# Quantising the input of the second FFN product on three engines instead of one

**Trace summary.** How to read it: one execution, slowest core, us unless ns; L and a number is a source line. 1 busy time by engine, 2 the same in 40 slices (tenths; PEclk the granted TensorE clock), 3 DMA queues, 4 the chain that set the end, 5 groups by cost and what they waited for, 6 DMA issues and landing times.

```text
span 3094.9 us, 40856 instructions; the slowest of 8 cores (3052.8 to 3094.9 us)
## 1 busy us (share of the span) xinstructions
PE 2519.6 (81%) x14000; PEld 1253.6 (41%) x14000; DVE 1988.4 (64%) x2502; ACT 1599.0 (52%) x2019; POOL 294.1 (10%) x189
## 2 busy tenths in 40 slices
PE   0277888888888885747667999999999995789998
PEld 0143444444444442423333444444444442334444
DVE  2576676766666675744765677777777757963343
ACT  0123666666666665753335666666666652224322
POOL 0000000000000000000111222122221220000000
PEclk9988999999999998878876999999999997999999
DMA  9935666866596668795215666767666654354663
GB/s 185 199 114 116 161 169 178 194 169 171 153 211 164 158 168 194 181 200 179 89 68 180 212 227 224 229 225 238 227 225 228 226 188 134 109 169 158 204 191 122
DMA packets 152459, 552.23 MB, mean 178 GB/s; under 512 B 16944, under 2 KB 24752, under 8 KB 145600
## 3 DMA queue, kind: packets, MB, share of 16 engines
q1 hardware_dynamic: 136128, 465.73, 46.2%
q0 software_dynamic: 16128, 83.89, 16.7%
HBM read 612.71 MB, written 20.74 MB: 205 GB/s over the span
## 4 chain that ended last, share of the span: by engine, by line
PE 57%; DVE 21%; DMA 9%; issue 7%; ACT 2%; another core or an unknown queue 1%; SPq 1%; DVEq 1%; POOL 0%; ACTq 0%; POOLq 0%
PE PA L1251 15%; PE PC L1251 7%; PE PB L1251 7%; PE PC L1108 6%; PE PC L1115 6%; DMA absr<-w 4%; DVE nm L648 4%; PE PA L1288 3%; PE PC L1130 2%; DVE qt L835 2%; PE PA L1168 2%; PE PA L1227 2%; PE PB L1178 2%; DMA wrg<-wmr 2%; PE PC L1288 2%
## 5 line engine op out<-in xcount | busy, mean ns | idle before, releaser
L768 DVE TENSOR_SCALAR tern<-wld 128x1024 bf16<-128x1024 f32 x384 | 372.5, 994 | 433.3 <-ACT wld L1041 320.0
L1041 ACT ACTIVATE wld<-wld,cst,rws 128x1024 f32<-128x1024 f32 x384 | 463.7, 1232 | 357.7 <-DMA wld<-w 356.3
L1251 PE MATMUL PA<-q,tern 128*128 128x512 bf16 x2048 | 456.1, 384 | 4.6 <-DVE tern L772 4.6
L977 ACT ACTIVATE pex<-PA,nm 128x2048 bf16<-128x2048 f32 x128 | 251.8, 1967 | 289.5 <-DVE nm L651 272.5
L1115 PE MATMUL PC<-h_sb,wrg 128*128 128x512 bf16 x1536 | 355.1, 385 | 27.1 <-DVE ksb L579 25.8
L648 DVE TENSOR_REDUCE nm<-PA 128x1 f32<-128x2048 f32 x128 | 292.5, 2285 | 107.3 <-PE PA L1168 107.3
L1251 PEld LDWEIGHTS PA<-q,tern 128*128 128x128 bf16 x2048 | 202.7, 99 | 252.8 <-issue 28.3
L963 ACT ACTIVATE absr<-absr 128x1024 f32<-128x1024 f32 x256 | 268.1, 1055 | 61.9 <-DMA absr<-w 61.5
L1288 PE MATMUL PA<-tern,hff 128*128 128x512 bf16 x1024 | 241.0, 390 | 50.1 <-DVE hff L838 42.3
L467 POOL TENSOR_TENSOR sqacc<-sqacc,ubuf 128x1024 f32<-128x1024 f32 x64 | 195.2, 3050 | 735.7 <-ACT ubuf L1050 735.7
L1108 PE MATMUL PC<-wvb,h_sb 128*128 128x512 bf16 x1024 | 229.4, 379 | 23.3 <-DVE qsb L579 16.8
(11 more groups left out here) (188 smaller groups left out, 3171.8 us busy)
## 6 DMA issues: line engine op xcount, KB each, us to landing
wld<-w SPq DMA_DIRECT2D x512, 512.0 KB, 5.1
absr<-w SPq DMA_DIRECT2D x256, 512.0 KB, 5.2
wrg<-wmr POOLq DMA_DIRECT2D x64, 512.0 KB, 11.5
mring<-wmc POOLq DMA_DIRECT2D x8, 2048.0 KB, 50.1
xrg<-x SPq DMA_DIRECT2D x16, 1024.0 KB, 8.2
wvb<-wv POOLq DMA_DIRECT2D x4, 2048.0 KB, 19.1
wrg<-wk POOLq DMA_DIRECT2D x16, 512.0 KB, 6.7
wrg<-wq POOLq DMA_DIRECT2D x16, 512.0 KB, 10.6
```

What stands on the lines that cost most here:

```text
L768: e.tensor_scalar(out=part(tn, hf, 1024), in0=part(wld, ring_of(tau, hf) % 4, 1024), scalar1=MAGIC, scalar2=-1.0, op0=ALU.subtract, op1=AL ...
L977: e.activation(out=part(pex, u % 2, 2048), in_=PA[:, :], func=AF.Exp, bias=nm[:, 4 + u % 4:5 + u % 4], scale=SCALE_S, accum_out=lsum[:, u ...
L1041: e.activation(out=part(wld, n % 4, 1024), in_=part(wld, n % 4, 1024), func=AF.Identity, scale=rws[:, col:col + 1], bias=cst[:, 2:3]).then ...
L1251: i = e.matmul(part(us[f % 2], th, 512), part(tn, kc, 128), q12[:, kc * OWN + th * 512:kc * OWN + (th + 1) * 512], start=(kc == 0), stop=( ...
```

**Old kernel.**

| what | value |
|---|---|
| timed runs | 3075.19 and 3338.47 us, median 3206.83 us |
| profiled execution, its own time | 3096.48 us |
| its span on the slowest core | 3094.9 us (cores 3052.8 to 3094.9) |
| busy over the span | PE 2519.6 us (81%), DVE 1988.4 (64%), ACT 1599.0 (52%), POOL 294.1 (10%) |
| second product, PE waiting before L1288 on PA | 50.1 us, of which on `hff` L838 42.3 and on `tern` L772 7.8 |
| 2640 to 2680 us (40 us) | DVE busy 37.77, PE 29.31, ACT 9.93, POOL 0.00 |
| 2920 to 2960 us (40 us) | PE busy 40.00, DVE 10.61, ACT 14.88, POOL 0.00 |

**Computes.**

```python
def activation_quant(x):
    scale = 127.0 / jnp.clip(jnp.max(jnp.abs(x), axis=-1, keepdims=True), EPS, None)
    return jnp.clip(jnp.round(x * scale), -128, 127) / scale

def weight_quant(w):
    scale = 1.0 / jnp.clip(jnp.mean(jnp.abs(w)), EPS, None)
    return jnp.clip(jnp.round(w * scale), -1, 1) / scale

def bitlinear(x, w):
    xn = rmsnorm(x)
    xq = xn + jax.lax.stop_gradient(activation_quant(xn) - xn)
    wq = w + jax.lax.stop_gradient(weight_quant(w) - w)
    return jnp.einsum('bsi,oi->bso', xq, wq)
...
h = silu(bitlinear(x, w1)) * bitlinear(x, w2)
return bitlinear(h, w3)        # x + gb * (this) is the output
```

**Modification.** In the first 16 steps the quantisation of an `hff` block becomes three operations: VectorE multiplies by `sbc` into one of four f32 buffers, ScalarE adds MAGIC in place, GpSimd subtracts MAGIC and writes `hff`. The last step of `make_tern` (the minimum with 1) for w3 tiles 2 to 17 goes from VectorE to GpSimd. The load of the gate vector `gbb` moves from before the first w3 tile to behind the fifth. In the last block of loop one, VectorE and ScalarE take w3 tile 0 only after the `ubuf` multiply and the Silu, and tile 1 after the last gate multiply.

```diff
-    qt3 = sb("qt3", [128, 2 * 1024], F32, 137)
+    qt3 = [sb("qt3%d" % i, [128, 1024], F32, kb) for i, kb in enumerate((137, 141, 153, 181))]
...
         for tau in range(128):
             load_tile(tau)
-        e.wait_ge(pe_f, 256)
-        e.wait_ge(row_st, 64 * 4)
-        e.dma_start(out=gbb[:, :], in_=row_d[3:4, :].broadcast_to((128, D))).then_inc(gb_ld, 16)
...
         for j in range(64):
             load_tile(128 + j)
             if j == 4:
+                e.wait_ge(pe_f, 256)
+                e.wait_ge(row_st, 64 * 4)
+                e.dma_start(out=gbb[:, :],
+                            in_=row_d[3:4, :].broadcast_to((128, D))).then_inc(gb_ld, 16)
                 e.wait_ge(pe_bd, 3)
...
+        for j in range(16):          # gpsimd_program, at its end
+            for k3 in range(4 * j, 4 * j + 4):
+                e.wait_ge(a_q3, k3 + 1)
+                e.tensor_scalar_add(out=part(hff, k3, OWN), in0=qt3[k3 % 4][:, :],
+                                    scalar1=-MAGIC).then_inc(p_q3)
+            e.wait_ge(v_t, 2 * (130 + j) + 2)
+            tn = part(tern, (130 + j) % 3, 2048)
+            e.tensor_scalar_min(out=tn, in0=tn, scalar1=1.0).then_inc(p_tern)
...
+            if 130 <= tau < 146:     # make_tern
+                return
             e.wait_ge(v_t, 2 * tau + 2)
             e.tensor_scalar_min(out=tn, in0=tn, scalar1=1.0).then_inc(v_tern)
...
-            make_tern(2 * f + 2)
+            if f < NFC - 1:
+                make_tern(2 * f + 2)
             e.wait_ge(pe_f, 4 * f + 2)
             if f:
                 e.wait_ge(p_sq, f)
             e.tensor_tensor(out=ubuf[:, :], in0=U1[f % 2], in1=du1[:, :],
                             op=ALU.mult).then_inc(v_u1)
-            make_tern(2 * f + 3)
+            make_tern(2 * f + 3 if f < NFC - 1 else 128)
         gate_mult(NFC - 1)
...
+        make_tern(129)
         e.wait_ge(pe_bd, 2)
         e.tensor_copy(out=sbc[:, :], in_=PA[:, 1024:2048]).then_inc(v_bd)
...
         def quant3(k3):
-            e.tensor_tensor(out=part(qt3, k3 % 2, 1024), in0=part(hff, k3, OWN), in1=sbc[:, :],
+            if k3 == 3:
+                e.wait_ge(pe_bd, 3)
+            elif k3 >= 4:
+                e.wait_ge(p_q3, k3 - 3)
+            e.tensor_tensor(out=qt3[k3 % 4][:, :], in0=part(hff, k3, OWN), in1=sbc[:, :],
                             op=ALU.mult).then_inc(v_qt)
-            e.wait_ge(v_qt, k3 + 1)
-            e.tensor_scalar(out=part(hff, k3, OWN), in0=part(qt3, k3 % 2, 1024), scalar1=MAGIC,
-                            scalar2=MAGIC, op0=ALU.add, op1=ALU.subtract).then_inc(v_q3)
...
-            if j == 1:
-                out_scale2()
             if j + 2 < 64:
                 make_tern(128 + j + 2)
+            if j == 2:
+                out_scale2()
...
         for f in range(NFC):         # scalar_program
             if f:
                 square_h(f - 1)
-            round_w(2 * f + 2)
+            if f < NFC - 1:
+                round_w(2 * f + 2)
             e.wait_ge(v_u1, f + 1)
             e.activation(out=ubuf[:, :], in_=ubuf[:, :], func=AF.Silu).then_inc(a_su)
-            round_w(2 * f + 3)
+            round_w(2 * f + 3 if f < NFC - 1 else 128)
         square_h(NFC - 1)
-        round_w(130)
-        round_w(131)
-        e.wait_ge(v_bd, 9)
-        e.activation(out=ms, in_=ms, func=AF.Sqrt, bias=cst[:, 1:2]).then_inc(a_bd)
-        for tau in range(132, 192):
-            round_w(tau)
+        round_w(129)
+        for j in range(62):
+            if j < 16:
+                for k3 in range(4 * j, 4 * j + 4):
+                    e.wait_ge(v_qt, k3 + 1)
+                    e.activation(out=qt3[k3 % 4][:, :], in_=qt3[k3 % 4][:, :], func=AF.Identity,
+                                 bias=cst[:, 2:3]).then_inc(a_q3)
+            if j == 1:
+                e.wait_ge(v_bd, 9)
+                e.activation(out=ms, in_=ms, func=AF.Sqrt, bias=cst[:, 1:2]).then_inc(a_bd)
+            round_w(130 + j)
...
-            e.wait_ge(v_tern, 128 + j + 1)     # tensor_program
+            if 2 <= j < 18:
+                e.wait_ge(p_tern, j - 1)
+            else:
+                e.wait_ge(v_tern, 128 + j + 1 - (16 if j >= 18 else 0))
             if dgq == 0:
-                e.wait_ge(v_q3, 4 * g + 4)
+                e.wait_ge(p_q3, 4 * g + 4)
```

More of the change, by code:

```diff
@@ L228, in build @@
     v_t, v_tern, v_u1, v_h, v_mx = sem("v_t"), sem("v_tern"), sem("v_u1"), sem("v_h"), sem("v_mx")
-    v_bd, v_qt, v_q3, v_acc, v_out = sem("v_bd"), sem("v_qt"), sem("v_q3"), sem("v_acc"), sem("v_out")
+    v_bd, v_qt, v_acc, v_out = sem("v_bd"), sem("v_qt"), sem("v_acc"), sem("v_out")
+    a_q3, p_q3, p_tern = sem("a_q3"), sem("p_q3"), sem("p_tern")
     a_rope, a_silu, a_std, a_ln, a_exp = (
@@ L862, in finish @@
             dgq, tt = m // 8, m % 8
+            if m == 0:
+                e.wait_ge(p_q3, NFC)
             e.wait_ge(pe_acc, m + 1)
```

**Effect.** The edit cost 3.2% of the run time.

The changed kernel takes 1.0323 times the time of the kernel before (95% interval 1.0276 to 1.037): 3.23% of 3082.22 us, the median before over ten runs, is about 100 us more. The median after, 3207.67 us over eleven runs, includes executions with one die at a lower clock, which the ratio leaves out. The profiled execution took 3197.43 us, its span 3195.9 us (before 3094.9).

The account below looks back on a forecast made before the run. The prediction took VectorE and GpSimd as excluding each other in the second FFN product's first sixteen steps: 43 us lost, 16 us gained from the earlier start, +27 us on about 3085 us, so 3112 us, range 3035 to 3190.

Parts of the forecast that it names:

- the direction: Whole kernel: forecast on the slow side, +27 us on about 3085 us; within 2% had chance 0.65.
- the earlier start: Before the second FFN product: reordered w3 work removes a wait of about 19 us before the last gate multiply; gain 16 us.
- the loss of over 2%: Whole kernel: slower by over 2%, chance 0.27.
- The strongest way to the other side: First sixteen steps: scalings share nothing with GpSimd, a step falls to about 7.5 us, saving 36 us; kernel 3033 us.
- GpSimd's operations: Each of the sixteen steps: four subtractions at 1.1 us and a minimum at 2.1 us, 6.5 us a step.
- the case of twice its estimate: Sixteen steps: GpSimd operations of twice the estimate would add another 104 us.
- adding the two engines' times: Sixteen steps: engines exclude each other, 5.9 + 6.5 = 12.4 us a step, 2.7 us more than now, losing 43 us.
- The evidence from loop one: Beside a 3.07 us GpSimd addition a rounding pair took 3.19 us instead of 1.30, read as engines not overlapping there.

**Why the prediction had the direction and missed the size.**

The main cause: GpSimd became the pace-setter of the second product's first sixteen steps. One step gives it four subtractions of 1024 elements and one minimum over 2048, which took 11.79 and 5.36 us, 17.1 us together and without a gap; VectorE alone had needed 9.74 us for its whole step. With VectorE's four scalings left out a step still took 17.0 us, so the time is GpSimd's own and not waiting for VectorE. Sixteen steps of 7.4 us more are 118 us; the earlier start gives back 19, and the kernel became about 100 us (3.23%) slower.

**The direction was right, in part by luck.** The prediction put its forecast on the slow side, at +27 us, and gave the loss of over 2% that came a chance of 0.27. It reached the slow side by adding VectorE's 5.9 us and an estimated 6.5 us of GpSimd's to a step of 12.4. One of these terms was far too small and the adding was wrong, and the two errors pull in opposite directions: with the measured 16.4 us for GpSimd the same sum forecasts about +185 us, and with the estimated 6.5 us and engines that overlap as they did here, GpSimd would not have set the step at all and the change might have gained (both cases are worked out, not run). The strongest way to the other side, a step of about 7.5 us because the scalings and GpSimd share nothing, did not happen: TensorE could start a step only every 17.1 us.

**The earlier start was right.** The prediction took 16 us from it. With that part alone the kernel took 0.9938 of the time before (0.9914 to 0.9962), 19 us less (12 to 27), and the broadcast scale was ready 12 us after the gate products' end instead of 32. The cause was the one read from the chain: the last gate multiply had sat in program order behind a w3 tile whose load was only issued after the products ended.

**The term that was mis-sized: GpSimd's operations.** The prediction estimated 1.1 us for a subtraction and 2.1 us for the minimum, 6.5 us a step, from a memset of 1024 elements in 962 ns. A memset only writes. With VectorE all but idle (busy 4.89 of 40 us, its scalings left out) the subtraction took 2770 ns in the median and the minimum 5.36 us, so 16.4 us a step, two and a half times the estimate. The remaining 0.7 us of the 17.1 are subtractions that overlap VectorE's operations. The nearer row was one that the prediction itself used for another purpose, GpSimd's addition in loop one, 3.07 us for 1024 elements: it has two inputs and not one, but it reads and writes, and 3 us for each subtraction would have been near. The prediction even carried the case of twice its estimate, at another 104 us, but only as a tail; added to its +27 us that is already above its range.

The Trainium skill's GPSIMD Engine Reference, section "Engine selection", calls GpSimd's one-input operations roughly line-rate. Read as one element a cycle in each partition, at the 1.2 GHz of its section "Specifications", that would be an estimate of 0.85 us for 1024 elements. The 2.77 us measured here disagree, and the measurement decides.

**The step that failed in the mechanism: adding the two engines' times.** The prediction summed VectorE's 5.9 us and GpSimd's time, as if they excluded each other. With the measured sizes that sum would be 5.9 + 16.4 = 22.3 us; the step was 17.1 us. They overlap for much of it, and the step is GpSimd's own chain: with VectorE's four scalings left out it was still 17.0 us (3177.74 us in one run). VectorE had the time to spare for which it was held: a scaling took 4.57 us beside the minimum, while GpSimd had no gap and TensorE waited for it.

**Where exclusion does decide.** With the quantisation back on VectorE and only the minimum on GpSimd, the kernel was 1.0159 times as slow as before (1.0071 to 1.0248), though GpSimd idled 7.70 us of each 13.9 us step: one add-and-subtract a step was held from 0.69 to 5.66 us, until GpSimd's minimum ended. The evidence from loop one that the prediction quoted, a rounding pair stretched from 1.30 to 3.19 us, was this effect, and it was read rightly for that pair; it does not hold for VectorE's scalings beside subtractions, and it is not what the changed kernel lost its time to. By the Trainium skill's page SBUF — State Buffer, section "Who interferes with whom", a `tensor_scalar` of VectorE in a two-port mode and a GpSimd operation block each other for the whole operation, and the first to issue wins. This run agrees: GpSimd's minimum had begun 1.09 us before the add-and-subtract, which ended 0.55 us after it; that VectorE was in such a mode no row shows. Beside a subtraction the measurement differs, and it decides. In the changed kernel a subtraction ran from 2725.70 to 2728.47, and of two rounding operations that began during it the first took its plain 0.69 us. Only the second was held, for 1.52 us in all, again to 0.55 us after GpSimd's end:

```profile
2725.70 2.77 POOL L474 TENSOR_SCALAR hff<-qt 128x1024 bf16<-128x1024 f32 x1
2726.89 0.69 DVE L778 TENSOR_SCALAR tern<-wld 128x1024 bf16<-128x1024 f32 x1 [4.55 <-PE PC L1314]
2727.50 1.52 DVE L778 TENSOR_SCALAR tern<-wld 128x1024 bf16<-128x1024 f32 x1
```

So the hold does not always last for the whole of GpSimd's operation; what decides it was not tried.

**Neither part of GpSimd's work was free by itself.** With the minimum alone on GpSimd about 49 us were lost, as just said. With the subtractions alone on GpSimd the kernel was 1.0148 times as slow as before (1.0118 to 1.0177): 12.3 us of subtractions and a 1.34 us gap in each step. By the trace the gap comes from program order on VectorE, where the scalings stand behind a weight tile that waits 4.7 us for TensorE; no run with another order tested it. Nor was a smaller share tried, such as one subtraction a step.

**What to carry to other kernels.**

Before work goes from a saturated engine to an idle one, add up what a step costs on the receiver, from a row of the nearest kind of operation (one that reads and writes as much), and compare it with the step as it is: 16.4 us on GpSimd against 9.74 us could not pay, with or without contention. Here operations of 0.69 us on VectorE (a fused add-subtract, a minimum) cost 2.77 or 5.36 us on GpSimd. Then ask which operations will run beside each other: the minimum alone filled 6.2 us of GpSimd's step and still lost 49 us, by holding VectorE. And look at program order where loops meet: 19 us came from issuing a load earlier and putting the work that waits for it behind the multiply that was ready.

**What the runs showed that was not expected.**

- GpSimd's times do not follow from the number of inputs or elements alone. At 1024 elements its two-input f32 addition of loop one took 3050 ns in the mean, more than the one-input subtraction (2770 ns, f32 in, bf16 out). At 2048 elements an f32 addition earlier in the same kernel took 4510 ns, less than the one-input bf16 minimum (5.36 us). Twice the elements cost the addition 1.46 us more, not another 3.05, so a time per element read at one size does not carry over to another. Why the minimum is so dear was not tried.
- How long VectorE is held depends on the pair. With the subtractions alone on GpSimd, a scaling that ran wholly beside one of them (2675.54 to 2676.75, the subtraction from 2673.61 to 2676.81) took 1.21 us, as if alone; others took up to 2.05 us, the median in the changed kernel. Beside the minimum a scaling took 4.57 us and ended 0.65 us before the minimum did; an add-and-subtract took 5.66 us and ended after it. GpSimd is held too: subtractions of 2.77 us took up to 3.84 us beside VectorE's operations. Why the pairs differ was not tried.
- TensorE's own work became longer too: after each 8.18 us wait the first 16 matmuls of a step took 5.45 us, where in the kernel that kept the earlier start alone, after waits of 1.0 to 2.7 us, 16 took 3.61 us in most steps from 2600 to 2700 us and 4.99 to 5.30 in the others. The granted clock was 0.79 in the mean from 2620 to 2820 us, between its levels of 1.2 and 2.4 GHz, and 0.93 from 2620 to 2720 us with the earlier start alone. No cost of it shows in the whole change, since GpSimd set the step without a gap.
